# Head-innermost strips in a banded attention: 2 KB packets and matmuls that read at a step of 8

**Trace summary.** One profiled execution on the slowest core, in us unless ns is written; L12 is line 12 of the kernel. 1 busy time (PEld: TensorE's weight loads), 2 busy tenths in 40 slices (PEclk: granted clock), 3 DMA queues, 4 the chain that ended last, 5 costly groups with the idle time before them and its releaser, 6 DMA issues.

```text
span 1543.9 us, 23675 instructions
## 1 busy us (share of the span) xinstructions
PE 1078.8 (70%) x8994; PEld 538.0 (35%) x8995; DVE 1107.0 (72%) x1729; ACT 1080.5 (70%) x511; POOL 1058.8 (69%) x293
## 2 busy tenths in 40 slices
PE   5149943666768787877876886877787775168974
PEld 4126632111323323323322432332332344146653
DVE  7514457777897897987989789789798876325534
ACT  1014412999999989989999999998999961023431
POOL 0443312999899889979989989978998930612342
PEclk9999975999999889999999999989999996579987
DMA  9111151000353236037036134323604735941132
GB/s 317 36 46 51 50 204 57 1 0 0 108 75 93 73 67 136 1 110 140 26 110 110 56 110 74 92 72 68 136 1 116 159 116 172 140 98 32 42 96 87
DMA packets 131750, 134.24 MB, mean 87 GB/s; under 512 B 74553, under 2 KB 110786, under 8 KB 130370
## 3 DMA queue, kind: packets, MB, share of 16 engines
q1 hardware_dynamic: 126786, 122.83, 32.7%
q0 software_dynamic: 4864, 10.00, 2.2%
HBM read 76.36 MB, written 56.44 MB: 86 GB/s over the span
## 4 chain that ended last, share of the span: by engine, by line
POOL 42%; PE 19%; ACT 14%; issue 11%; DVE 10%; DMA 3%; SPq 1%; DVEq 0%; POOLq 0%; ACTq 0%
POOL A L539 39%; ACT A L601 6%; ACT A L607 6%; PE CT L1136 6%; PE ACC L1157 4%; POOL sorted_tokens L513 2%; PE ACC L1150 2%; DVE LT L745 1%; DMA band<-R 1%; DVE A L905 1%; DVE X L876 1%; PE ACC L1200 1%; DVE A L719 1%; PE MX L1251 1%; DVE RD L975 1%
## 5 line engine op out<-in xcount | busy, mean ns | idle before, releaser
L539 POOL TENSOR_TENSOR A<-DPAD 128x4092 f32<-128x4092 f32 (+5 forms) x96 | 691.9, 7228 | 71.1 <-PE ACC L1200 70.7
L1200 PE MATMUL ACC<-A,WSEL 128*32 128x512 f32 (+15 forms) x4032 | 505.2, 617 | 184.4 <-ACT A L601 154.8
L905 DVE SCALAR_TENSOR_TENSOR A<-SPAD,PCOL,CT 128x1022 f32<-128x1022 f32 (+15 forms) x504 | 596.9, 1246 | 47.6 <-PE ACC L1200 47.4
L601 ACT ACTIVATE A<-A,BDMG 128x3072 f32<-128x3072 f32 (+15 forms) x128 | 456.2, 3564 | 19.4 <-POOL A L539 18.8
L607 ACT ACTIVATE A<-A 128x3072 f32<-128x3072 f32 (+15 forms) x128 | 444.4, 3472 | 23.2 <-DVE A L905 23.2
L1200 PEld LDWEIGHTS ACC<-A,WSEL 128*32 128x32 f32 x4032 | 114.8, 112 | 461.4 <-issue 217.2
L539 POOL TENSOR_TENSOR A<-DPAD,DNOW 128x3072 f32<-128x3072 f32 (+3 forms) x32 | 218.4, 6825 | 58.9 <-DVE DPAD L889 50.2
L576 ACT ACTIVATE A<-A 128x512 f32<-128x512 f32 x88 | 55.4, 630 | 284.7 <-DVE A L862 284.7
L522 POOL DMA_INDIRECT expert_outputs<-A x88 | 85.3, 970 | 209.0 <-DVE A L869 203.3
L513 POOL DMA_INDIRECT sorted_tokens<-LT,A x64 | 62.3, 974 | 95.8 <-DVE A L828 76.9
L857 DVE TENSOR_SCALAR A<-ACC,COLS 128x128 f32<-128x128 f32 x48 | 16.8, 351 | 85.3 <-PE ACC L1143 80.7
(11 more groups left out here) (178 smaller groups left out, 1241.6 us busy)
## 6 DMA issues: line engine op xcount, KB each, us to landing
R<-band SPq DMA_DIRECT2D x32, 1024.0 KB, 7.7
exponentials<-LT SPq DMA_DIRECT2D x8, 2080.0 KB, 6.3
R<-exponentials SPq DMA_DIRECT2D x8, 2048.0 KB, 12.5
band<-R SPq DMA_DIRECT2D x128, 128.0 KB, 6.4
sorted_tokens<-R SPq DMA_DIRECT2D x2, 3096.0 KB, 13.4
A<-sorted_tokens SPq DMA_DIRECT2D x88, 64.5 KB, 1.9
YT<-in_L_ffn_b_dram SPq DMA_DIRECT2D x2, 2048.0 KB, 13.2
LT<-expert_outputs SPq DMA_DIRECT2D x8, 512.0 KB, 5.6
```

The lines of the kernel that those rows point to most:

```text
L539: pool.tensor_tensor(DQ[m % 2][:, 0:n, lo:T], one, other, ALU.subtract).then_inc(diff_d, 1)
L601: act.activation(quad, quad, ACT.Gelu, bias=BDMG[:, :], scale=-1.0 if negated(m) else 1.0).then_inc(gelu_d, 1)
L905: last = dve.scalar_tensor_tensor(BQ[m % 2][:, i, lo:T], SPAD[:, PAD - back:PAD - back + T - lo], PCOL[:, HORIZON - 1 - j:HORIZON - j], SP ...
L1200: last = pe.matmul(sums[32 * q:32 * q + 32, cols], WSEL[:, kind, k, :], src, start=(k == 0), stop=(k == 3), tile_position=(0, 32 * q), ski ...
```

**Starting point.**

| What | Value |
|---|---|
| time, median of 3 | 1552.48 us |
| the profiled execution's own time | 1545.71 us |
| its span | 1543.9 us |
| PE (TensorE matmul) busy | 1078.8 us (70%) |
| DVE (VectorE) busy | 1107.0 us (72%) |
| ACT (ScalarE) busy | 1080.5 us (70%) |
| POOL (GpSimd) busy | 1058.8 us (69%) |
| packets of the hardware DMA queue | 126786, 122.83 MB, 32.7% of 16 engines |
| packets in all / under 512 B | 131750 / 74553 |
| writes to `band`, x128, 128 KB each | 6.4 us from issue to landing |
| reads of `band`, x32, 1024 KB each | 7.7 us from issue to landing |

**Task.**

```python
# B, T, C = 4, 1024, 128; nh = 16 heads, bd = 16, hs = 8; delta = 64
disp_win = _windows(disp, delta)
val_win = _windows(val, delta)
strain = disp_win - disp[:, :, :, None, :]
bond_act = gelu(strain @ W_strain + rel_emb @ W_pos)
bond_logits = (bond_act @ W_bond)[..., 0]
damage_act = gelu(strain @ W_dmg + b_dmg)
damage = sigmoid((damage_act @ W_dmg_out)[..., 0] + b_dmg_out[0])
logits = where(cmask, bond_logits - 10.0 * damage, -inf)
weights = softmax(logits, axis=-1)
out = einsum('bntd,bntde->bnte', weights, val_win)
out = out.transpose(0, 2, 1, 3).reshape(B, T, C) @ W_cproj

x = x + 0.5 * ffn(layernorm(x))       # top-1 of 8 experts, D 128, F 512
x = x + attn(layernorm(x))
x = x + 0.5 * ffn(layernorm(x))
```

**Patch.** A strip holds its lags (and its query columns) outermost and the 8 heads innermost. Three things follow. VectorE's copy to `WT` keeps the order that PSUM has. A write to `band` takes for each of 64 keys one run of 512 elements (2 KB), where it took 8 runs of 64 elements (256 B), and the diagonal steps by 8 elements per key instead of 1. In the matmuls of the numerators the moving operand `bands[keys, i, head, first:first + width]` has a step of 8 elements (32 bytes) between columns, where it was contiguous. Bytes, matmuls, reads of `band` and all waits are unchanged.

```diff
         WT = [R[:, GROUPS * T + i * HH * HORIZON:GROUPS * T + (i + 1) * HH * HORIZON].rearrange(
-            "p (h j) -> p h j", h=HH) for i in range(4)]
+            "p (j h) -> p j h", h=HH) for i in range(4)]
...
-        BW = [bw.rearrange("p i (h c) -> p i h c", h=HH) for bw in BWF]
+        BW = [bw.rearrange("p i (c h) -> p i h c", h=HH) for bw in BWF]
...
                             to = bass.AP(tensor=band_d.tensor, offset=(n * P + z * KEYS) * HH * BANDW,
-                                         ap=[[HH * BANDW + 1, KEYS], [BANDW, HH], [1, HORIZON]])
-                            sp.dma_start(to, WT[n % 4][z * KEYS:(z + 1) * KEYS, :, :]
+                                         ap=[[HH * BANDW + HH, KEYS], [1, HORIZON * HH]])
+                            sp.dma_start(to, WT[n % 4][z * KEYS:(z + 1) * KEYS, :, :].rearrange("p j h -> p (j h)")
                                          ).then_inc(band_written[n % 4], 16)
...
-                            dve.tensor_copy(WT[blk % 4], MX[blk % 2][:, :].rearrange("p (j h) -> p h j", h=HH)
+                            dve.tensor_copy(WT[blk % 4], MX[blk % 2][:, :].rearrange("p (j h) -> p j h", h=HH)
                                             ).then_inc(wt_ready, 1)
...
-                bands = LTS_BW[c - 2].rearrange("p i (h c) -> p i h c", h=HH) if v == UNITS - 1 and c >= 2 else \
+                bands = LTS_BW[c - 2].rearrange("p i (c h) -> p i h c", h=HH) if v == UNITS - 1 and c >= 2 else \
                     BW[c % 2]
```

**Estimate beforehand.** ScalarE and GpSimd pace steady units; SyncE's strip queue holds the last. Freeing 12.2 us plus about 2, put at 13, with no sums penalty, gave 1552.5 - 13 = 1539.5 us; forecast 1540, range 1535 to 1574.

**Outcome.** Run time went up by 1.9%.

The changed kernel took 1581.49 us (median of 4 runs, 1580.55 to 1581.92) against 1552.43 us for the kernel before (4 runs on the same chip): a ratio of 1.0189, 95% interval 1.0173 to 1.0205. It is slower by 29 us. So up to some 6 us of the 34.8 may not be the change's.

A forecast was written before the change was run, and what follows sets the result against it.

The forecast's parts named there:

- The step that failed: Numerators' matmuls on TensorE: reading at a 32-byte step carries no penalty, so they stay at 8.5 us per unit.
- a weak sign: VectorE's maxima read PSUM at the same step, 512 elements in 0.69 us, hinting that TensorE's stepped read is unpenalized.
- The forecast's own way to slower: Stepped read doubles the sums: 4.5 x 7 = 31 us in steady units plus 8 us in the last; slower 0.33.
- the term of the steady units: Seven steady units: TensorE hands buffers back 4 us later after the first pair, some 4.5 x 7 = 31 us.
- How longer sums become a longer unit: Steady units: TensorE hands buffers back 4 us later, and ScalarE and GpSimd have no room for it.
- Nothing gained from the transfers in a steady unit: Steady units: the strips' trip is covered and sums never wait, so smaller descriptors and shorter landings are worth nothing.
- The gain in the last unit: Last unit's end: SyncE's strip queue shortens until GpSimd's scatter is the wall; 13 us of gain.
- two terms that missed in opposite ways: Before the experts: first tile can be asked for 12.2 us sooner, and its load gains about 2 us.
- The 2.4 us: Last unit: GpSimd's scatter, last issue ending at 1343.3 us, lands 2.4 us later, at 1345.7.

**Why the prediction was wrong.**

**The main cause.** Reading the moving operand at a step of 8 float32 elements nearly doubles the time of the numerators' matmuls, called the sums here (8.6 us a unit became 16.1), and TensorE has no room for it. With this step alone, on the old layout and the old packets of 256 B, the kernel took 1593.29 us against 1545.26 us, 48.0 us more. With the packets of 2 KB alone and contiguous reads it took 1535.45 us, 9.8 us less. The change is the two together, and measured 29 us slower (34.8 us between the two traces).

**The step that failed: the read was taken to be free.** The forecast of 1540 us put the sums at their old 8.5 us per unit because nothing in the trace spoke against it, and took as a weak sign that VectorE's maxima read PSUM at the same step in 0.69 us. That is another engine and another memory, and it says nothing of TensorE's stream from SBUF. Measured, the first of a unit's three groups of sums went from 4.29 to 8.20 us. With another step in each unit it took 4.29, 4.46, 6.32, 8.10, 8.22, 8.04 and 8.21 us at steps of 1, 2, 3, 4, 5, 6 and 8 elements: the cost is complete as soon as each element lies 16 bytes from the last. The Trainium skill, Advanced Engine Details and Errata, section SBUF Cachelines, says that SBUF has cachelines of 16 bytes, that it takes at least two hits on a line to absorb the memory's latency, and that another line at each access costs a penalty. The runs agree with that rule: at 8 bytes two elements share a line and the read is nearly free, at 12 bytes only some do, and from 16 bytes on none. The Trainium skill, SBUF — State Buffer, under Door 1: The DMA port swizzle, gives 4 fp32 as how far one can step for free; the measurement decides, and at 4 the sums took 8.10 us, as long as at 8.

**The forecast's own way to slower came near in its total, in part by luck.** It was that the stepped read doubles the sums, that buffers come back 4 us later in each of seven steady units, 31 us in all, and that the last unit loses 8 us more: 1579 us, given a chance of a third. The forecast's range ended at 1574 us, below this number. Measured in the traces, the seven units lose 40.8 us up to the scatter of the tokens (34.1 over six periods, of 125.2 us before and 130.9 after, and 6.7 in the last), and the loop over the experts, where the last unit's sums stand, loses 6.1 us. So the term of the steady units was a quarter too small. It priced only the first group of sums, 4 us later, while the two other groups of a unit are longer by 3.6 us together. That 1579 still lies near 1581.49 is luck in part: by the medians of one chip the whole change cost 29.1 us, but by the two traces, in which the single terms are measured, 34.8.

**How longer sums become a longer unit was argued rightly.** The argument was that TensorE hands buffers back later and that ScalarE and GpSimd have no room for it. TensorE works in order, so the sums delay the reductions behind them; VectorE waits for both, ScalarE, busy for 96% of the steady units, waits for VectorE (23.2 us of such waits became 54.1), and GpSimd's waits for TensorE went from 71.1 to 111.0 us. With the sums issued twice instead, contiguous, the same waits were 49.7 and 106.0 us and the kernel lost 43.4 of the same 48.0 us: nearly all of it is the occupancy of TensorE and not the manner of reading. The remaining 4.7 us was not split further.

**Nothing gained from the transfers in a steady unit: right.** The forecast was that shorter landings are worth nothing there, as the sums never wait for their strips. With the packets alone, the last of the eight units began at 1124.48 us against 1124.64.

**The gain in the last unit: right in its mechanism and near in size, with two terms that missed in opposite ways.** The forecast was 13 us between the scatter and the experts, as SyncE's queue of writes stops being the last thing that TensorE waits for and GpSimd's scatter becomes it: 12.2 us until the first tile can be asked for and about 2 us in the tile's own load. It was 12.1 us in the changed kernel and 11.0 us with the packets alone, where the first tile came 11.2 us earlier. The issue of four writes fell from 8.8 to 2.8 us, with 64 packets of 2 KB in place of 512 of 256 B, and the scatter became the wall, as forecast. But it landed 6.5 us after its last issue began (7.5 us with the packets alone) and not 2.4, so the tile was asked for only 9.2 us sooner after the scatter's start (8.1 with the packets alone), while its own load fell from 4.9 to 2.0 us, 2.8 to 2.9 us of gain. The 2.4 us was a median of the whole span; the 24 scatters of the last unit landed in 8.5 us (median) in the trace of the kernel before.

**What stays open.** The effects of the parts by medians, +48.0 and -9.8 us, add up to 38.2 us, where the whole was measured at +29.1 us on another chip; by the traces they are +49.6 and -10.5 us, 39.1 in all, against 34.8. The changed kernel was not run on the chip of the parts, so what of this gap is the chip's isn't known. By the traces the packets gave 14.8 us of span beside the step (1593.5 to 1578.7) and 10.5 us without it (1543.9 to 1533.4). Between scatter and first tile they gave 12.2 and 11.0 us; 2.4 us of the difference lies in the experts' loop, and its cause was not looked into.

**What to carry to other kernels.**

A layout that makes a transfer's packets longer is paid for by whoever reads the result: for float32, keep the innermost step of TensorE's moving operand at 8 bytes or less, and count a step of 16 to 32 bytes as twice the time of its matmuls (4.29 us became 4.46 and 8.04 to 8.22); other types and longer steps were not measured. Here the good part was in one queue at the end, 10 us, and the cost was in every unit. What longer work on a busy in-order engine costs depends on its place: 3.9 us more of sums lengthened a unit by 0.6 us and 7.7 us more by 6.9, while 1.9 us more in one matmul group that VectorE waits for lengthened a unit by 5.1. So a small test of one unit can mislead on the sum.

And a landing time taken as the median of a whole span can be far off where the queues are full: 2.4 us against 8.5 us here.

**What the runs showed that was not expected.**

- The penalty of a stepped read saturates: 8.10, 8.22, 8.04 and 8.21 us at steps of 16, 20, 24 and 32 bytes, and it is nearly the same factor for one stream over 128 partitions (1.98 to 3.92 us) as for four streams side by side over 64.
- The projection of the bond alone, 1.94 us longer in one place, made the unit that it stands in 5.1 us longer (127.5 us against 122.4), with its sums contiguous. Why so much was not looked into.
- Reads of the strips that the change didn't touch landed in 5.2 us instead of 7.7 once the small writes before them were gone. They took 7.5 us with the step alone, on the old packets, and 5.4 us with the packets alone.
